# A graph layer by eight relation weights made once instead of mixed sums, with the check and two loads of the first stage moved

## The chip, the cores and the metric

The kernel runs on one core of a Trainium2 chip. The metric is the device time of one execution in microseconds (us); the time before is the median of three runs. One more execution was profiled, and every row below comes from that one.

The engines have short names here: PE is TensorE (PEld its weight loads), DVE is VectorE, ACT is ScalarE, POOL is GpSimd, SP is SyncE. SP, ACT and POOL issue DMA transfers; the row gathers (indirect DMAs) are POOL's.

## The reference

A graph of 6250 nodes with 256 values each and 206250 edges of 8 types goes through two relational graph layers, a matrix chosen by the type of each node, and a routed block of 8 experts of which each node uses 2. Cut to what matters:

```python
def _rgcn_conv(x, edge_index, edge_type, basis, comp, root, bias):
    W = jnp.einsum('rb,bde->rde', comp, basis)        # 8 relations from 4 bases
    h = jnp.einsum('nd,rde->nre', x, W)
    msg = h[src, edge_type]
    seg = dst * R + edge_type
    sums = jax.ops.segment_sum(msg, seg, num_segments=n * R)
    cnt = jax.ops.segment_sum(ones, seg, num_segments=n * R)
    mean = sums / jnp.maximum(cnt, 1.0)[:, None]
    return mean.reshape(n, R, -1).sum(axis=1) + x @ root + bias
...
h = relu(_rgcn_conv(layernorm(x), ..., basis0, comp0, root0, bias0))
h = relu(_rgcn_conv(h, ..., basis1, comp1, root1, bias1))
x = x + (h @ lin_w[type] + lin_b[type])
xn = layernorm(layernorm(x)) * gamma + beta           # then 8 experts, the best 2 of each node
x = x + sum over e of weight_e * (gelu(xn @ W1[e] + b1[e]) @ W2[e] + b2[e])
```

All is float32. The kernel keeps a node's row as three bfloat16 parts whose sum is the float32 value.

## The kernel before

**Stages.** The first stage (to about 122 us) normalizes the nodes in 7 groups of 7 x 128, splits them into three bfloat16 parts, stores these rows as table 0 in DRAM (one store a group, L386 in `store_group`), turns the nodes into `featT`, and makes the tables of edges: the source rows of each tile of 128 edges and their targets. At its end DVE checks that the tables hold every edge (`check_tables`, L943 to L963); its outcome, `general_known`, decides between the fast path and a general one, and all engines wait for it.

**Layer 0** goes over 98 blocks of 64 nodes, two blocks to a pair (49 pairs). A block has 17 or 18 tiles of edges. For each tile POOL issues one gather of 128 rows (L625) into one of 18 places of `slot`; PE multiplies them with one-hot matrices (`one_hots`, DVE, L1072), one product with ones for the counts (L1455) and six for the sums (L1459), into the PSUM banks `C` and `S`. POOL may reuse three places when PE has worked off the tiles in them (`used`), so POOL can be up to a block ahead of PE. When a block is summed, `scale` on DVE takes the reciprocal of the counts (L1089, L1090) and writes the means to `scaled` (L1097); PE may not start on the next block before that.

The eight relations are not multiplied one by one. `mix_half` (L1043 to L1062) adds the eight means of each node with the coefficients `comp0` into four mixes, one for each basis: 32 DVE instructions for each of the two blocks of a pair. Their running sums lie in PSUM (`accumulated`, banks 6 and 7), only the last ones go to `mixed` in SBUF. Then `transform` on PE (L1477) multiplies the four mixes with the four bases and adds the root product: for each half of the outputs, 2 halves of the inputs times (1 root + 4 bases), 20 products in all. ACT applies the relu (L765), PE turns the result (`turn`, L1500), multiplies it with the second root (L1506) and makes the bias of the node's type (L1510, into the upper half of bank 5). `save` on DVE copies the root product to `featT`, after it has waited for that product and for the bias, makes the parts, and adds the bias; `publish` on ACT stores the rows to table 1 (L777). Layer 1 gathers from table 1, so its first gather waits until the last rows of layer 0 have landed.

**Order.** PE runs in layer 0: block 2p, `transform` of pair p-1, block 2p+1, `turn` of pair p-1. DVE runs in a pair: `scale` of the first block, one-hots, `mix_half`, `scale` of the second block, `save` of the pair before, `mix_half`, one-hots, `bias_mask`. Before the first block DVE splits the second biases of the experts (`split_b2`).

**Layer 1** has the same gathers (49 pairs), mixes on DVE with both inputs in SBUF (`mix_bases`, L1036), and between them the experts of the pairs before.

**SP in the first stage** loads groups, stores groups, loads the small weights: 9 copies of the second biases `b2` (L414, 8 KB each), `br`, `Wr`, then `basis0` (L419, 1024 KB), then stores the edge tables (L424 to L426), stores group 2, loads group 6, and stores the groups 3 to 6 as they come; then it loads the indices of the first two blocks (L466 to L468) and `lin_w` (L488, 1280 KB). The groups 4 to 6 of ACT and POOL wait for the store two groups before, whose place they write.

## Time and profile before

| | us |
|---|---|
| median of 3 runs | 4497.84 |
| lowest, highest | 4496.26, 4507.66 |
| the profiled execution, its own time | 4496.87 |
| its span, first to last instruction | 4494.1 |
| PE busy | 3618.3 (81%) |
| DVE busy | 3421.2 (76%) |
| POOL busy | 3236.8 (72%) |
| mean granted clock of PE, as a share of full speed | 0.788 |

Busy shares are averages over the stages: the first stage to 122 us, layer 0 to 2260 us, then layer 1 with the experts. In layer 0 PE has a mean granted clock of about 0.6 of full speed; in layer 1 it is at full clock. What is worth something in one stage may be worth nothing in another, so the rows below are taken by stage.

### The profile page before, as it was taken

The page shows a single profiled execution, that of the slowest core. Times are in us where ns is not written, and L with a number is a line of the kernel's source. Part 1 is how long each engine was busy: PE and PEld are TensorE (multiplying, and loading weights), DVE is VectorE, ACT ScalarE, POOL GpSimd, SP SyncE. Part 2 cuts the span into 40 slices and gives each one's busy share as a digit, 9 for nine tenths or more (in the row PEclk, how much of TensorE's full clock was granted, in tenths as well). Part 3 has the DMA queues.
Part 4 walks back from the last instruction along what each step waited for, and adds up shares of the span by engine and source line. Part 5 has one row for each costly group of instructions (what it writes and reads, how often), then busy time and mean ns, then how long its engine had stood idle before and what let it go on. Part 6 is the DMA issues. An engine that isn't in the chain of part 4 may idle for free.

```text
span 4494.1 us, 123763 instructions
## 1 busy us (share of the span) xinstructions
PE 3618.3 (81%) x37972; PEld 3178.6 (71%) x37973; DVE 3421.2 (76%) x10154; ACT 884.9 (20%) x2488; POOL 3236.8 (72%) x3388
## 2 busy tenths in 40 slices
PE   2566676666666666666549999999999999999999
PEld 2355555555555555555438999999999999999998
DVE  6688888888888888888737777676777767677674
ACT  5000000000000000000003333333333333333333
POOL 1677777777777777777567777777777777777771
PEclk6565665665656656666569999999999999999999
DMA  7666655555565665555456666665666666666661
GB/s 222 180 195 199 175 170 170 166 170 170 167 171 167 169 170 166 170 169 168 134 166 177 173 173 173 173 175 171 176 173 172 173 174 177 173 174 173 173 174 29
DMA packets 359133, 763.03 MB, mean 170 GB/s; under 512 B 130168, under 2 KB 182237, under 8 KB 358786
## 3 DMA queue, kind: packets, MB, share of 16 engines
q0 software_dynamic: 215360, 663.86, 51.5%
q1 hardware_dynamic: 129509, 81.69, 6.9%
q10 hardware_dynamic: 14112, 16.06, 1.0%
q14 instruction: 129, 1.05, 0.1%
q8 instruction: 23, 0.38, 0.0%
HBM read 725.56 MB, written 35.78 MB: 169 GB/s over the span
## 4 chain that ended last, share of the span: by engine, by line
PE 56%; POOL 16%; issue 14%; DMA 10%; DVE 2%; SPq 1%; ACT 1%; POOLq 0%; DVEq 0%; ACTq 0%
POOL slot L625 16%; PE bank L1546 15%; PE bank L1559 15%; PE bank L1459 9%; PE bank L1491 7%; DMA slot<-table,idx 7%; PE bank L1521 3%; PE bank L1455 2%; PE bank L1522 2%; DMA off<-off_d 2%; PE bank L1487 1%; SPq L467 0%; SPq L466 0%; PE bank L1536 0%; DVE inv L1090 0%
## 5 line engine op out<-in xcount | busy, mean ns | idle before, releaser
L625 POOL DMA_INDIRECT slot<-table,idx x3354 | 3214.8, 958 | 1080.2 <-issue 994.6
L1459 PE MATMUL bank<-hot,slot 128*128 (+1 forms) x21168 | 1144.0, 203 | 64.8 <-DMA slot<-table,idx 55.4
L1459 PEld LDWEIGHTS bank<-hot,slot 128*128 128x128 bf16 x21168 | 923.0, 104 | 129.2 <-issue 70.6
L1455 PE MATMUL bank<-hot,ones_b 128*128 x1764 | 387.3, 220 | 685.3 <-DMA slot<-table,idx 376.0
L1455 PEld LDWEIGHTS bank<-hot,ones_b 128*128 128x128 bf16 x1764 | 180.5, 102 | 945.9 <-issue 930.8
L1546 PE MATMUL bank<-root_sb,ffn_w 128*128 128x128 f32 x6272 | 772.6, 278 | 0.0
L1559 PE MATMUL bank<-ffn_w,act 128*128 128x256 f32 x3136 | 759.8, 385 | 1.3 <-DVE root_sb L1193 1.1
L1546 PEld LDWEIGHTS bank<-root_sb,ffn_w 128*128 128x128 f32 x6272 | 740.7, 192 | 8.0
L1057 DVE SCALAR_TENSOR_TENSOR bank<-scaled,small,bank 128x128 f32<-128x128 f32 x2352 | 665.1, 351 | 20.8
L1559 PEld LDWEIGHTS bank<-ffn_w,act 128*128 128x128 f32 x3136 | 564.7, 190 | 63.1 <-issue 1.4
L1036 DVE SCALAR_TENSOR_TENSOR mixed<-scaled,comp_sb,mixed 128x256 f32<-128x256 f32 x1372 | 573.7, 480 | 10.5
L793 ACT ACTIVATE act<-bank,small 128x128 f32<-128x128 f32 x1568 | 445.9, 368 | 589.3 <-PE bank L1546 559.8
L1491 PE MATMUL bank<-mixed,basis_sb 128*128 128x128 f32 x3136 | 472.0, 310 | 0.0
L1491 PEld LDWEIGHTS bank<-mixed,basis_sb 128*128 128x128 f32 x3136 | 451.7, 227 | 0.2
L1097 DVE TENSOR_TENSOR scaled<-bank,inv 128x512 f32<-128x512 f32 x392 | 378.6, 1042 | 77.2 <-PE bank L1459 48.9
L1090 DVE RECIPROCAL inv<-inv 128x512 f32<-128x512 f32 x98 | 328.6, 3353 | 3.3
L1072 DVE TENSOR_SCALAR hot<-iota_b,rel 128x56 bf16<-128x56 bf16 x1872 | 283.7, 257 | 3.6 <-issue 2.0
L1089 DVE TENSOR_SCALAR inv<-bank 128x512 f32<-128x512 f32 x98 | 67.7, 691 | 281.4 <-PE bank L1459 281.4
L765 ACT ACTIVATE hcur<-bank,small 128x128 f32<-128x128 f32 x98 | 30.6, 363 | 1111.1 <-PE bank L1491 1019.7
L1193 DVE SCALAR_TENSOR_TENSOR root_sb<-bank,wfull,root_sb 128x256 f32<-128x256 f32 x343 | 165.6, 483 | 99.1 <-PE bank L1559 88.9
L1145 DVE SCALAR_TENSOR_TENSOR rest<-bank,tmask,rest 128x256 f32<-128x256 f32 x196 | 94.7, 483 | 115.0 <-PE bank L1522 115.0
L772 ACT ACTIVATE parts<-bank 128x256 bf16<-128x256 f32 x49 | 18.8, 384 | 699.9 <-PE bank L1500 699.9
(169 smaller groups left out, 2563.9 us busy)
## 6 DMA issues: line engine op xcount, KB each, us to landing
slot<-table,idx POOLq DMA_INDIRECT x3354
inv<-inv_d SPq DMA_DIRECT2D x98, 256.0 KB
table<-ffn_w SPq DMA_DIRECT2D x7, 1344.0 KB, 6.5
table<-parts ACTq DMA_DIRECT2D x49, 192.0 KB
ffn_w<-in_L_ffn_W_dram SPq DMA_DIRECT2D x16, 512.0 KB, 5.6
typed_x_d<-zn ACTq DMA_DIRECT2D x49, 128.0 KB
zn<-in_x_dram SPq DMA_DIRECT2D x48, 128.0 KB
root_sb<-typed_x_d SPq DMA_DIRECT2D x48, 128.0 KB
```

Of the source, the lines that this page charges most:

```text
L625: gp.indirect_dma_start(out=slot[:, k, :], out_offset=None, in_=table[layer], in_offset=bass.IndirectOffsetOnAxis(ap=idx[:, h, k:k + 1], a ...
L793: last = sc.activation(act[:, e % 2, c, :], HP[e % 2][:, c * P:(c + 1) * P], ACT.Gelu, bias=b1_sb[:, e * HCH + c:e * HCH + c + 1])
L1036: ins = v.scalar_tensor_tensor(out=mixed[:, b, :, :], in0=scaled[:, at, :, r, :], scalar=s, in1=mixed[:, b, :, :], op0=ALU.mult, op1=ALU.add)
L1057: ins = v.scalar_tensor_tensor(out=to, in0=scaled[:, 0, :, r, nodes], scalar=s, in1=acc, op0=ALU.mult, op1=ALU.add)
L1072: last = v.tensor_scalar(hot[:, h, k, :], iota_b[:, :], rel[:, h, k:k + 1], None, ALU.is_equal)
L1090: ch.link(v.reciprocal(iv, iv))
L1097: last = v.tensor_tensor(scaled[:, at, k, :, h * BD:(h + 1) * BD].rearrange("p r n -> p n r"), S[k][:, :].rearrange("p (n r) -> p n r", r= ...
L1455: t.matmul(C[:, at], ones_b[:, :], oh, start=(k == 0), stop=(k == TILES - 1), skip_group_check=True)
L1459: last = t.matmul(S[f][:, at], slot[:, k, q * D + f * P:q * D + (f + 1) * P], oh, start=(k == 0 and q == 0), stop=(k == TILES - 1 and q == ...
L1491: last = t.matmul(T[:, o_ * P:(o_ + 1) * P], basis_sb[:, b, k, o_ * P:(o_ + 1) * P], mixed[:, b, k, :], start=(layer == 1 and n == 1), sto ...
L1546: last = t.matmul(HP[e % 2][:, c * P:(c + 1) * P], w1_sb[:, e, k, c * P:(c + 1) * P], xnT[:, k, :], start=(k == 0), stop=(k == HALVES - 1))
L1559: last = t.matmul(YP[e % 2][:, 0:D], act[:, e % 2, c, :], w2_sb[:, e, c, :], start=(c == 0), stop=(c == HCH - 1))
```

## The change

Layer 0 no longer mixes means. Once, before the first block is scaled, DVE makes the eight weights W[r] = sum over b of comp[r, b] * basis[b] (`make_relations`, 32 instructions of 128x512). Four of them go to `basis_sb`, two to the memory of `mixed` and two to that of `act`, which layer 0 does not need otherwise; the bases themselves are loaded to the memory of `lin_w`, which comes only after them (in layer 0, after the ninth pair). `transform` multiplies the means in `scaled` with the eight weights: 2 halves times 2 halves times (1 root + 8 relations), 36 products. `scaled` is used in two copies in turn. `mix_half` and its sums in PSUM are gone; the bias of a type goes to bank 6, and `save` waits for it only at its end.

In the first stage the check is cut in three (`mark_edges`, `count_edges`, `choose_path`), the store of the last group goes in two transfers (`store_last`: the first two parts of each row, then the third), the nine loads of `b2` come after the stores, and `split_b2` after the first pair.

```diff
+        w_lo = basis_sb
+        w_mid = mixed[:, :, :, :].rearrange("p b k n -> p (b k n)").rearrange("p (r k d) -> p r k d", r=2, k=HALVES)
+        w_hi = act[:, :, :, :].rearrange("p a c n -> p (a c n)").rearrange("p (r k d) -> p r k d", r=2, k=HALVES)
+        def relation(r, k, cols):
+            if r < 4:
+                return w_lo[:, r, k, cols]
+            return (w_mid if r < 6 else w_hi)[:, r % 2, k, cols]
+        basis0_sb = linw_sb[:, 0:NBASIS, :, :]
...
+            def store_last(i, g):
+                sp.wait_ge(g_hi, g + 1)
+                sp.wait_ge(g_mid, g + 1)
+                sp.dma_start(tab_g[g][:, :, 0:2 * D],
+                             gparts[i][:, :, 0:2, :].rearrange("p t q d -> p t (q d)")).then_inc(g_out[i], 16)
+                sp.wait_ge(g_lo, g + 1)
+                sp.dma_start(tab_g[g][:, :, 2 * D:3 * D], gparts[i][:, :, 2, :]).then_inc(g_out[i], 16)
...
-            for j in range(PARTS):
-                for i in range(PARTS):
-                    at = j * 32 + i * EXPERTS
-                    sp.dma_start(b2_sb[at:at + EXPERTS, :], b2).then_inc(weights_in, 16)
...
-            sp.wait_ge(srcs_out, 32)
-            sp.dma_start(basis_sb[:, :, :, :].rearrange("p b k e -> p (b k) e"),
+            sp.wait_ge(start_ready, 1)
+            sp.dma_start(basis0_sb.rearrange("p b k e -> p (b k) e"),
                          basis0.rearrange("b (k p) e -> p (b k) e", p=P)).then_inc(basis_in[0], 16)
...
-            for g in range(3, GROUPS):
+            for g in range(3, GROUPS - 1):
                 store_group(g % 2, g)
+            store_last(0, GROUPS - 1)
...
+            def make_relations():
+                dve.wait_ge(basis_in[0], 16)
+                for b in range(NBASIS):
+                    for r in range(R):
+                        s = comp_sb[0][:, r * NBASIS + b:r * NBASIS + b + 1]
+                        w = relation(r, slice(0, HALVES), slice(0, D))
+                        if b == 0:
+                            ins = v.tensor_scalar(w, basis0_sb[:, b, :, :], s, None, ALU.mult)
+                        else:
+                            ins = v.scalar_tensor_tensor(out=w, in0=basis0_sb[:, b, :, :], scalar=s, in1=w,
+                                                         op0=ALU.mult, op1=ALU.add)
...
+                ins.then_inc(relations_ready, 1)
...
             def save(p):
                 dve.wait_ge(root_ps, p + 1)
-                dve.wait_ge(bias_ps, p + 1)
...
-                v.tensor_tensor(zn[:, :], BIAS, zn[:, :], ALU.add).then_inc(bias_added, 1)
+                dve.wait_ge(bias_ps, p + 1)
+                v.tensor_tensor(zn[:, :], YP[0][:, 0:D], zn[:, :], ALU.add).then_inc(bias_added, 1)
...
                 def body(p, more=True):
                     scale(0, 0, p, p)
                     if more:
                         one_hots(0, p + 1)
-                    mix_half(p, 0)
                     scale(0, 1, p, p)
-                    if more:
-                        save(p - 1)
-                    mix_half(p, 1)
+                    save(p - 1)
...
             def transform(layer, G, p):
-                pe.wait_ge(mixed_ready, G + 1)
                 if layer == 0:
+                    pe.wait_ge(relations_ready, 1)
+                    pe.wait_ge(sc_ready, p * 2 + (START + 2))
                     pe.wait_ge(relu_done, START + p)
...
+                    for o_ in range(HALVES):
+                        cols = slice(o_ * P, (o_ + 1) * P)
+                        for k in range(HALVES):
+                            t.matmul(T[:, cols], root_sb[:, 0, k, cols], featT[:, k, bass.ds(p * P, P)],
+                                     start=(k == 0), stop=False)
+                            for r in range(R):
+                                last = t.matmul(T[:, cols], relation(r, k, cols), scaled[:, at, k, r, :],
+                                                start=False, stop=(k == HALVES - 1 and r == R - 1))
```

DVE, the end of the first stage, from the rest of group 5 (L883 before, L901 in the change) on; `slot<-scaled` and `found<-slot` are the check, `grstd` is the scale of a group. Before:

```order
L883 TENSOR_TENSOR ffn_w<-ffn_w 128x1792
L891 TENSOR_TENSOR ffn_w<-ffn_w 128x7x256
L883 TENSOR_TENSOR ffn_w<-ffn_w 128x1792
L887 CAST ffn_w<-ffn_w 128x7x256
L891 TENSOR_TENSOR ffn_w<-ffn_w 128x7x256
L944 TENSOR_SCALAR slot<-scaled 128x1764
L945 SCALAR_TENSOR_TENSOR slot<-scaled,slot 128x1764
L947 COPY zn<-slot 128x98
L948 TENSOR_REDUCE found<-slot 128x1
L950 TENSOR_TENSOR found<-found,short 98x1
```

and in the change:

```order
L901 TENSOR_TENSOR ffn_w<-ffn_w 128x1792
L909 TENSOR_TENSOR ffn_w<-ffn_w 128x7x256
L968 TENSOR_REDUCE found<-slot 128x1
L970 TENSOR_TENSOR found<-found,short 98x1
L901 TENSOR_TENSOR ffn_w<-ffn_w 128x1792
L905 CAST ffn_w<-ffn_w 128x7x256
L909 TENSOR_TENSOR ffn_w<-ffn_w 128x7x256
```

The reduction and its subtraction stand before the rest of the last group now, and the first three operations of the check further up, between the low part of group 3 and the scale of group 5.

PE, the transform of a pair in layer 0 (the general path's copy, which has the same products), its first half of the outputs. Before:

```order
L1487 ISA
L1487 MATMUL bank2<-featT,root_sb 128x128
L1491 MATMUL bank2<-mixed,basis_sb 128x128 x4
L1487 ISA
L1487 MATMUL bank2<-featT,root_sb 128x128
L1491 MATMUL bank2<-mixed,basis_sb 128x128 x4
```

and its second half in the change:

```order
L1504 MATMUL bank2<-featT,root_sb 128x128
L1507 MATMUL bank2<-scaled,basis_sb 128x128 x4
L1507 MATMUL bank2<-scaled,mixed 128x128 x2
L1507 MATMUL bank2<-scaled,act 128x128 x2
L1504 MATMUL bank2<-featT,root_sb 128x128
L1507 MATMUL bank2<-scaled,basis_sb 128x128 x4
L1507 MATMUL bank2<-scaled,mixed 128x128 x2
L1507 MATMUL bank2<-scaled,act 128x128 x2
```

For each root product eight others follow in place of four; in the first half of the change each of them has a small instruction ahead of it that sets the address of its copy of `scaled`.

## Rows read from the trace of the kernel before

**Rows 1.** Groups of instructions from 121 to 2225 us: the gathers.

```profile
L625 POOL DMA_INDIRECT slot<-table,idx x1677 | 1588.9, 947 | 531.2 <-issue 494.6 <-PE bank L1459 21.0 <-DMA off<-off_d 15.5
```

**Rows 2.** Timeline of POOL: start, us, engine, line, operation, count, [idle before, releaser].

```profile
122.32 0.98 POOL L625 DMA_INDIRECT slot<-table,idx  x1 [20.51 <-issue]
...
999.08 0.95 POOL L625 DMA_INDIRECT slot<-table,idx  x1 [0.30 <-issue]
...
2220.95 0.95 POOL L625 DMA_INDIRECT slot<-table,idx  x1 [0.30 <-issue]
2260.21 0.94 POOL L625 DMA_INDIRECT slot<-table,idx  x1 [38.31 <-issue]
...
2311.54 1.21 POOL L625 DMA_INDIRECT slot<-table,idx  x1 [0.30 <-issue]
```

**Rows 3.** What POOL waited for, whole span: us in total, times, longest.

```profile
POOL slot L625 <- issue: 994.6, 3073, 38.3
POOL slot L625 <- PE bank L1459: 60.3, 198, 0.3
```

**Rows 4.** Stretches: length, busy time by engine (instructions), PE clock, DMA share, GB/s.

```profile
70.00:72.00 2.00, 0.00 (x0) 0.00 (x0) 1.96 (x4) 0.00 (x0) 0.38 (x1) 0.50 0.11 25
...
1000.00:1200.00 200.00, 136.31 (x1415) 110.26 (x1415) 170.49 (x522) 6.71 (x19) 151.25 (x161) 0.60 0.59 167
...
3000.00:3200.00 200.00, 200.00 (x2149) 186.35 (x2146) 146.31 (x414) 72.09 (x207) 152.37 (x157) 1.00 0.61 173
```

(The engines are PE, PEld, DVE, ACT and POOL, in this order.)

**Rows 5.** Timeline of SP's queue: the loads of the second biases.

```profile
68.24 3.03 SPq L414 DMA_DIRECT2D scaled<-in_L_ffn_b_dram  x9
```

**Rows 6.** Chain that ended last, first stage: start, us, what.

```profile
76.81 11.16 DMA table<-ffn_w
...
111.38 1.00 DVE slot L944
...
112.40 2.01 DVE slot L945
...
114.68 1.91 DVE found L948
...
119.41 0.31 DVE last_count L961
```

**Rows 7.** Timeline of DVE: four places.

```profile
89.97 0.20 DVE L874 RECIPROCAL grstd<-gvar 128x7 f32<-128x7 f32 x1 [5.80 <-ACT gvar L691]
...
105.24 2.02 DVE L883 TENSOR_TENSOR ffn_w<-ffn_w 128x1792 f32<-128x1792 f32 x1 [1.30 <-ACT ffn_w L707]
...
2253.84 0.42 DVE L1106 COPY featT<-bank 128x256 f32<-128x256 f32 x1 [0.86 <-PE bank L1510]
...
2310.65 8.50 DVE L1036 SCALAR_TENSOR_TENSOR mixed<-scaled,comp_sb,mixed 128x256 f32<-128x256 f32 x20
```

**Rows 8.** Source line L386 from 105 to 123 us: the last store.

```profile
L386 SPq DMA_DIRECT2D table<-ffn_w x1: 368/368/368, 111.5 to 111.5; - x1
...
DMA to landing us min/median/max: 5.2/5.2/5.2
```

**Rows 9.** Chain that ended last, around a transform of layer 0.

```profile
1003.82 1.71 PE bank L1491 x8
...
1008.32 0.89 PE bank L1491 x8
...
1010.13 0.20 PE bank L1455
```

**Rows 10.** Chain that ended last, between the two layers.

```profile
2232.85 1.90 DVE scaled L1097 x2
...
2244.10 0.80 PE bank L1487 x2
...
2250.05 0.91 PE bank L1491 x8
...
2255.66 3.48 DMA table<-parts
```

More of the change, by code:

```diff
@@ L38 @@
 GROUPS = PAIRS // GROUP
+STORES = (5, 3)
 PARTS = 3
@@ L485, in _ @@
             for i in range(2):
-                sp.wait_ge(g_out[i], 16 * (4 - i))
+                sp.wait_ge(g_out[i], 16 * STORES[i])
             sp.wait_ge(g_Tc, GROUPS)
-            sp.dma_start(linw_sb[:, :, :, :].rearrange("p t k d -> p (t k) d"),
-                         lin_w.rearrange("t (k p) d -> p (t k) d", p=P)).then_inc(ffn_in, 16)
+            for j in range(PARTS):
+                for i in range(PARTS):
+                    at = j * 32 + i * EXPERTS
+                    sp.dma_start(b2_sb[at:at + EXPERTS, :], b2).then_inc(b2_in, 16)
             def load_expert(e):
@@ L1040, in mix_bases @@
                 if last_ == MIXES:
-                    ins.then_inc(mixed_ready, 1)
-            def mix_half(p, h):
-                nodes = slice(h * BD, (h + 1) * BD)
-                dve.wait_ge(sc_ready, p * 2 + (START + 1 + h))
-                for j in range(MIXES):
-                    r, b = divmod(j, NBASIS)
-                    s = comp_sb[0][:, r * NBASIS + b:r * NBASIS + b + 1]
-                    acc = accumulated(b)[:, :, nodes]
-                    to = acc if r < R - 1 else mixed[:, b, :, nodes]
-                    if h == 0 and j == MIXES - NBASIS and (not isinstance(p, int) or p > 0):
-                        dve.wait_ge(tr_done, p)
-                    if r == 0:
-                        ins = v.tensor_scalar(to, scaled[:, 0, :, r, nodes], s, None, ALU.mult)
-                    else:
-                        ins = v.scalar_tensor_tensor(out=to, in0=scaled[:, 0, :, r, nodes],
-                                                     scalar=s, in1=acc, op0=ALU.mult, op1=ALU.add)
-                    if b == NBASIS - 1 and r < R - 1:
-                        ch.link(ins)
-                if h == 1:
                     ins.then_inc(mixed_ready, 1)
@@ L1085, in scale @@
                 summed(dve, G, h)
+                at = bass.ds(p & 1, 1) if layer == 0 and not isinstance(p, int) else slice(at, at + 1)
                 iv = inv[:, h, :]
@@ L1092, in scale @@
                     dve.wait_ge(inv_in[h], p * 16 + 16)
-                if h == 0:
-                    dve.wait_ge(mixed_ready, G if layer == 0 or isinstance(p, int) and p == 0 else G - 1)
+                if h == 0 and layer == 1:
+                    if isinstance(p, int) and p < 2:
+                        dve.wait_ge(tr_done, PAIRS)
+                    else:
+                        dve.wait_ge(mixed_ready, p - 1)
                 for k in range(HALVES):
                     last = v.tensor_tensor(
-                        scaled[:, at, k, :, h * BD:(h + 1) * BD].rearrange("p r n -> p n r"),
-                        S[k][:, :].rearrange("p (n r) -> p n r", r=R),
-                        iv.rearrange("p (n r) -> p n r", r=R), ALU.mult)
+                        scaled[:, at, k, :, h * BD:(h + 1) * BD].rearrange("p a r n -> p a n r"),
+                        S[k][:, :].rearrange("p (a n r) -> p a n r", a=1, r=R),
+                        iv.rearrange("p (a n r) -> p a n r", a=1, r=R), ALU.mult)
                 last.then_inc(sc_ready, 1)
@@ L1477, in transform @@
             def transform(layer, G, p):
-                pe.wait_ge(mixed_ready, G + 1)
                 if layer == 0:
+                    pe.wait_ge(relations_ready, 1)
+                    pe.wait_ge(sc_ready, p * 2 + (START + 2))
                     pe.wait_ge(relu_done, START + p)
-                elif not isinstance(p, int) or p > 1:
+                    at = slice(p & 1, (p & 1) + 1) if isinstance(p, int) else bass.ds(p & 1, 1)
+                    for o_ in range(HALVES):
[6 more added lines that the diff above has]
+                                                start=False, stop=(k == HALVES - 1 and r == R - 1))
+                    last.then_inc(tr_done, 1)
+                    return
+                pe.wait_ge(mixed_ready, p + 1)
+                if not isinstance(p, int) or p > 1:
                     pe.wait_ge(b2_added, p)
@@ L1485, in transform @@
                     for k in range(HALVES):
-                        if layer == 0:
-                            t.matmul(T[:, o_ * P:(o_ + 1) * P], root_sb[:, 0, k, o_ * P:(o_ + 1) * P],
-                                     featT[:, k, bass.ds(p * P, P)], start=(k == 0), stop=False)
                         for b in range(NBASIS):
@@ L1491, in transform @@
                             last = t.matmul(T[:, o_ * P:(o_ + 1) * P], basis_sb[:, b, k, o_ * P:(o_ + 1) * P],
-                                            mixed[:, b, k, :], start=(layer == 1 and n == 1),
+                                            mixed[:, b, k, :], start=(n == 1),
                                             stop=(n == NBASIS * HALVES))
```

41 lines of the change are left out of this document (23 added, 18 removed).

## The prediction

> **What bounds the kernel now.** I read four views in this order: the groups of instructions over layer 0, what POOL waited for, the busy time in stretches of each layer, and the chain that ended last at the two places where the stages meet.
>
> POOL issues the row gathers of L625, 1677 of them in layer 0 [rows 1]. The first starts at 122.32 us, the last at 2220.95, the first of layer 1 at 2260.21 [rows 2]: 1676 steps in 2098.63 us, 1.252 us each. A single undisturbed step is 0.95 us busy and 0.30 of issue, also 1.25 [rows 2]. The idle time of POOL is put down almost wholly to issue; what it waited for PE is 60.3 us in 198 times with 0.3 as the longest, no more than the usual gap [rows 3]. Layer 0 is therefore POOL's stream from first to last gather, and nothing else sets its length. PE is busy for 136 of 200 us there and DVE for 170 [rows 4]: both keep up with POOL. In layer 1 PE is busy for all of 200 us at full clock and POOL for 152 [rows 4]; that stage is PE's, and the change leaves its work as it is.
>
> So the big edit, 64 mixing instructions a pair taken off DVE, is off the path for 48 of 49 pairs. Time can move in three places: before the first gather, between the last gather of layer 0 and the first of layer 1, and in POOL's 1.252 us.
>
> **Part 1: the second biases loaded later.** SP issues the nine loads of L414 in 3.03 us from 68.24, and the basis load and the table stores only behind them [rows 5]. From 70 to 72 us the DMA engines are busy for 0.11 of the time [rows 4]: they wait for SP. What follows fills them. The store of group 2, issued at 76.81, takes 11.16 us to land [rows 6]; ACT waits for it, and DVE stands idle for 5.80 us for a root of ACT behind that, up to 89.97 [rows 7]. Without the nine loads the basis load starts 3.0 us sooner, and the queue ahead of that store is shorter by nearly as much. Bounds: 0 (the store's own data sets its landing) and 3.0; I take 2.5, since the engines were idle while SP was late.
>
> **Part 2: the check in pieces.** The chain before the first gather runs through the check on DVE: L944 at 111.38, then 2.01 and 1.91 and a short subtraction, up to 116.8, then small steps up to the decision at some 119.8 [rows 6]. The first operations (3.3 us) move ahead of the scale of group 5, where DVE is idle for 5.80 us [rows 7]; with part 1 some 3.3 of that are left, and the cover just holds. Without it up to 3.3 us would come back. The sum of 1.91 and its subtraction move ahead of the rest of group 6, where DVE is idle for 1.30 us [rows 7]: of 2.1 us 0.8 stay. So the decision is known 5.4 - 0.8 = 4.6 us sooner.
>
> **Part 3: the last store in two.** POOL waits for the last store before it reads the decision. The store was issued at 111.5 and took 5.2 us [rows 8], to 116.7; the later decision hid it. After part 2 the store is late: 116.7 + 0.8 = 117.5 against 115.2 for the decision. Now two thirds of the data leave some 2 us sooner, when DVE has the middle part, and one third at the end; with one more issue on SP I expect the last third to land 1 us sooner than the whole would, at 116.5. The gain is 119.8 - 116.5 = 3.3, with PE's first sums done early 3.5. Bounds: 2.3 (the store lands as before, 0.8 late) and 4.6 (the decision is last).
>
> Front in all: 6.0 us, from 2.3 to 7.6. The first gather starts at about 116.3.
>
> **Part 4: the eight relation weights, made once.** New on DVE before the first scale: 8 products and 24 product-sums of 128x512. The trace has the latter at 128x256 from SBUF to SBUF, 20 in 8.50 us, 0.425 each [rows 7], and at 1764 columns, 2.01 us [rows 6]: 1.05 ns a column, so 0.425 + 0.27 = 0.69 at 512. A product of 1764 columns takes 1.00 [rows 6]; at 512 I put it at 0.45. Together 3.6 + 16.6 = 20.2 us. DVE had a long idle stretch there, since the first block's 17 gathers take 21 us and their landing some more; two one-hots (36 instructions) stand ahead. An overrun of a us or two falls on POOL's lead (part 5). Cost on the path 0.
>
> Their price on POOL is another matter. Where DVE runs the mixes of L1036 (two inputs in SBUF, 2310.65 to 2319.15 [rows 7]), the gather at 2311.54 takes 1.21 us in place of 0.95 [rows 2]; in layer 0 before the mixes keep their sums in PSUM, and the gather at 999.08 has 0.95. At the least I count 0.4 us (that one gather's 0.26, and twice the length), at the most 0.26 on each of 13 gathers, 3.4. I take 1.5, paid once, on the stream that is the bound.
>
> **Part 5: the transform in layer 0.** It has 36 products in place of 20, each two instructions on PE: 72 in place of 40. It starts at 1003.03 (two root instructions, 0.79 us, ahead of the first row of [rows 9]), and the next block at 1010.13 [rows 9]. Eight instructions take 1.71 us near its start and 0.89 at its end [rows 9], 0.214 and 0.111 each: the granted clock was 1.2 GHz after a stretch with gaps and became 2.4 GHz while the transform ran. 32 more instructions after the rise cost 32 x 0.111 = 3.6 us. The next block then starts at about 1013.7. Who waits for it? Its first gather was issued at 999.08 [rows 2], and POOL needs its first three tiles back 17 steps later, at 1020.4. PE needs some 0.6 us a tile, so they are back at 1015.5, 4.9 us early. The block (17 tiles, 10.3 us) ends at 1024.0, near the landing of its last gather, so the lead isn't used up from pair to pair. Cost 0. DVE, with 64 instructions a pair fewer, gains nothing either: a scale already starts when its block ends.
>
> **Part 6: between the layers.** Here all of it is on the path, once. The last scale ends at 2234.75, DVE mixes for 9.2 us, PE runs the transform from 2244.10 to 2250.96, and the store of the new rows is issued at 2255.66 [rows 10]. Now the transform starts at about 2234.85, 9.25 us sooner, and lasts 6.86 + 3.55 = 10.4: gain 5.7. Bounds: slow to its end (72 x 0.214 = 15.4, gain 0.7), or fast all along (8.0, gain 8.1), since PE's idle time ahead of it is shorter. I take 5.7, by the rows of this same transform. And save() no longer waits for the bias product: the copy of L1106 waited 0.86 us for L1510 [rows 7]. Gain 0.8, from 0 to 0.9. Sum 6.5, from 0.7 to 9.0.
>
> **Sum.** 6.0 + 6.5 - 1.5 = 11.0 us. Against the profiled execution (4496.87 us, span 4494.1) that is 4485.9; it lies 1.0 below the median of 4497.84, so 4486.8 for the median. With all bounds on one side: 7.6 + 9.0 - 0.4 = 16.2 gained, 4481.6; on the other 2.3 + 0.7 - 3.4, nothing gained, 4498.2.
>
> [...]
>
> **The rivals.**
> 1. *Front or tail gains little*: the transform between the layers stays at 1.2 GHz (0.7 in place of 5.7), or the early stores land no sooner. 4491 to 4494. For it: at the tail PE starts slow. Against: the clock rises within the transform in [rows 9] and [rows 10].
> 2. *POOL is locked out while the relations are made* (slower). It decides where POOL loses more than the 12.5 gained elsewhere: at 24 x 0.69 = 16.6 us the kernel takes 4497.84 - 12.5 + 16.6 = 4502. Against: a single 0.26 us in [rows 2], under 20 such instructions.
> 3. *PE becomes the bound of layer 0*: the longer transform stays at 1.2 GHz. A pair then costs 15.4 + 0.9 (gap) + 10.3 (block) + 7.1 (end of a block to the start of the next [rows 9]) + 10.3 = 44.0 us and not 42.6; 1.4 x 48 = 67 us, so 4554. It decides from a transform of 14 us on. Against: as for rival 1.
> 4. *Gathers become quicker with DVE relieved.* 0.01 us a gather would be 17 us, 4470. Against: the first gather of layer 1, far from any mix, takes 0.94 us, as one in the thick of layer 0 does [rows 2].
> 5. *Both ends gain more than I count*: 4482.
>
> **How the numbers follow.** Forecast, about 4487 (4482.5 to 4491): 0.62. Rival 1: 0.16. Rival 2: 0.04. Rival 3: 0.03. Rival 4: 0.02. Rival 5, under 4482.5: 0.13. A measurement of this kernel can tell about 0.3%, 13.5 us, from no change; that bound lies at 4484.3, close to the forecast. Of the forecast's 0.62 I count 0.11 beyond it; with rivals 4 and 5 faster has 0.26, slower (over 4511) 0.04, and the same 0.70. The range goes from 4477 (rival 5 and a few us of scatter; the three runs differ by 11) to 4500.
>
> **What would show it.** Right: the first gather at about 116; 1.252 us a gather in layer 0; a few gathers over 1.0 us between 121 and 141; transforms of 9.5 to 11 us; 32 to 33 us from the last gather of layer 0 to the first of layer 1, not 39.3; the same 2234 us from there to the end. Wrong: POOL waiting for PE in layer 0 for more than 0.3 us at a time; a first gather after 120; a transform without a fast part; layer 1 longer or shorter by over 3 us.

## The result, and the profile after

| | before | after |
|---|---|---|
| median (18 runs each), us | 4496.69 | 4488.70 |
| ratio, with its 95% interval | | 0.9982 (0.9976 to 0.9989) |
| profiled execution: span, us | 4494.1 | 4486.8 |
| first gather | 122.32 | 115.97 |
| first to last gather of layer 0 | 2098.63 | 2101.96 |
| last gather of layer 0 to the first of layer 1 | 39.26 | 33.77 |
| from there to the end | 2233.89 | 2235.12 |

The forecast was 4486.8, within 0.3% of before; the time is 1.9 us above it, and the change is worth 8.0 us by the medians, where 11.0 was forecast. The stages give the span's 7.3: 6.35 gained, 3.33 lost, 5.49 gained, 1.23 lost. One of the 18 runs of each kernel was far slower (4886.92 and 9847.38 us) and moves neither median.

The timeline of POOL in the changed kernel, which answers to [rows 2] (start, us, engine, line, operation, count, idle before and releaser):

```profile
115.97 0.98 POOL L643 DMA_INDIRECT slot<-table,idx  x1 [16.46 <-issue]
...
118.53 0.95 POOL L643 DMA_INDIRECT slot<-table,idx  x1 [0.31 <-issue]
119.78 1.27 POOL L643 DMA_INDIRECT slot<-table,idx  x1 [0.30 <-issue]
121.35 1.28 POOL L643 DMA_INDIRECT slot<-table,idx  x1 [0.30 <-issue]
122.94 1.18 POOL L643 DMA_INDIRECT slot<-table,idx  x1 [0.30 <-issue]
124.42 1.02 POOL L643 DMA_INDIRECT slot<-table,idx  x1 [0.30 <-issue]
...
2217.93 0.95 POOL L643 DMA_INDIRECT slot<-table,idx  x1 [0.30 <-issue]
2251.70 0.94 POOL L643 DMA_INDIRECT slot<-table,idx  x1 [32.82 <-issue]
```

The first and the last two rows are the borders of the table above. The rows between are the start of layer 0: three gathers of 1.2 to 1.3 us, where [rows 2] have 0.95.

The timeline of DVE in the same stretch, the groups of `make_relations` and what follows:

```profile
119.23 1.70 DVE L1057 TENSOR_SCALAR basis_sb<-linw_sb,small 128x512 f32<-128x512 f32 x4
...
122.55 2.74 DVE L1059 SCALAR_TENSOR_TENSOR basis_sb<-linw_sb,small,basis_sb 128x512 f32<-128x512 f32 x4
...
143.18 0.69 DVE L1109 TENSOR_SCALAR inv<-bank 128x512 f32<-128x512 f32 x1 [4.40 <-PE bank L1477]
```

A product takes 0.43 us and a product-sum 0.69. The eight products run from 119.23 to 122.51, over the first two of the three long gathers; the third starts 0.4 us behind them, under the first product-sums. DVE then waits 4.40 us for PE, so the 19.5 us of relations are covered, as forecast.

What POOL waited for, and two of the stretches, which answer to [rows 3] and [rows 4] (in the second block: busy time of PE, PEld, DVE, ACT and POOL, then clock, DMA share, GB/s):

```profile
POOL slot L643 <- issue: 970.8, 3026, 32.8
POOL slot L643 <- PE bank L1477: 77.1, 253, 0.3
```

```profile
1000.00:1200.00 200.00, 153.32 (x1578) 127.39 (x1576) 89.59 (x229) 7.12 (x20) 151.55 (x160) 0.65 0.59 167
3000.00:3200.00 200.00, 200.00 (x2153) 186.61 (x2152) 149.80 (x416) 73.37 (x211) 152.17 (x157) 1.00 0.62 175
```

POOL still waits for PE by no more than its usual 0.3 us gap. DVE falls from 170 to 90 of 200 us and PE rises from 136 to 153, and POOL's stream does not move: the big edit is off the path.

The chain that ended last, in the first stage and between the layers, which answers to [rows 6, 8, 10] (start, us, what), and a row of SP's queue from there:

```profile
75.67 9.93 DMA table<-ffn_w
...
101.64 1.91 DVE found L968
...
109.85 3.69 DMA table<-ffn_w
...
2232.93 3.15 PE bank L1507 x16
...
2240.33 1.80 PE bank L1507 x16
...
2246.03 4.61 DMA table<-parts
```

```profile
2242.14 0.39 SPq L541 DMA_DIRECT2D basis_sb<-in_L_gnn_basis_dram  x1
```

The store of group 2 lands in 9.93 us in place of 11.16, the sum of the check (`found`) lies 13 us further up, and the chain ends through the store of the last third and no longer through the decision. Between the layers 16 instructions (eight products) take 3.15 us at the start and 1.80 at the end: the clock is granted at 1.2 GHz from 2232.3 to 2235.7 and at 2.4 from there on. The last store takes 4.61 us, against 3.48 in [rows 10], with the load of the second bases issued 3.9 us ahead of it.

### The profile page after: what moved, and what is told of

Same layout as the page of the kernel before. It is cut to its first block, busy times and chain, and to the rows that moved or that the text cites. A ratio compares the mean times of both kernels' runs of the same rounds, so it can differ in the third digit from the quotient of the medians.

```text
span 4486.8 us, 123997 instructions
## 1 busy us (share of the span) xinstructions
PE 3789.1 (84%) x39540; PEld 3353.5 (75%) x39541; DVE 2570.1 (57%) x7050; ACT 884.6 (20%) x2488; POOL 3241.5 (72%) x3388
## 4 chain that ended last, share of the span: by engine, by line
PE 67%; issue 12%; POOL 9%; DMA 6%; DVE 4%; SPq 0%; ACT 0%; POOLq 0%; DVEq 0%; ACTq 0%
PE bank L1574 16%; PE bank L1587 15%; PE bank L1477 12%; POOL slot L643 9%; PE bank L1507 8%; PE bank L1473 4%; DMA slot<-table,idx 4%; PE bank L1519 4%; PE bank L1549 3%; PE bank L1550 2%; DVE inv L1110 2%; PE bank L1504 1%; DMA off<-off_d 1%; DVE scaled L1119 1%; DMA table<-ffn_w 0%
## 5 line engine op out<-in xcount | busy, mean ns | idle before, releaser
L1119 DVE TENSOR_TENSOR scaled<-bank,inv 128x512 f32<-128x512 f32 (+1 forms) x392 | 378.8, 1042 | 90.8 <-PE bank L1477 48.7
L1507 PE MATMUL bank<-scaled,basis_sb 128*128 (+1 forms) x1568 | 256.0, 317 | 0.0
L1507 PEld LDWEIGHTS bank<-scaled,basis_sb 128*128 128x128 f32 x1568 | 241.7, 235 | 0.0
L1519 PE MATMUL bank<-mixed,basis_sb 128*128 128x128 f32 x1568 | 188.7, 279 | 0.0
L1519 PEld LDWEIGHTS bank<-mixed,basis_sb 128*128 128x128 f32 x1568 | 180.6, 193 | 0.0
```

The costliest lines, as they stand in the source:

```text
L1119: last = v.tensor_tensor(scaled[:, at, k, :, h * BD:(h + 1) * BD].rearrange("p a r n -> p a n r"), S[k][:, :].rearrange("p (a n r) -> p a ...
L1507: last = t.matmul(T[:, cols], relation(r, k, cols), scaled[:, at, k, r, :], start=False, stop=(k == HALVES - 1 and r == R - 1))
L1519: last = t.matmul(T[:, o_ * P:(o_ + 1) * P], basis_sb[:, b, k, o_ * P:(o_ + 1) * P], mixed[:, b, k, :], start=(n == 1), stop=(n == NBASIS ...
```

## The experiments

Each kernel is the changed kernel with one edit, if nothing else is said. They ran in three groups, each on one chip. On the chips of the second and third group a gather's step is 1.254 us and not 1.251, 5 us on layer 0, so times are compared inside a group and the rest by stages.

### The first stage

`e_front_only` is the kernel before with parts 1 to 3 alone; the mixes on DVE stay.

> The kernel before with the front alone: the check in three pieces, the last store in two transfers, the second biases loaded after the stores; layer 0 mixes as before. Theory (the parts add, and the front has nothing to do with the relations): first gather at 115 to 117 us in place of 122.3, layer 0 2098.6 us from its first to its last gather (no stretched gathers, since no relations are made), 39.3 us between the layers, some 6 us off the time. Rival (the front's gain came with the lighter layer 0, for instance from the removed mixes or the later load of lin_w): first gather at 119 or later.

Measured: first gather at 116.10, layer 0 2098.79, between the layers 39.77, layer 1 2238.92; 4495.49 us, before 4498.17. The front's gain is its own, and layer 0 keeps the length it had before (2098.63). Layer 1 shows 3.8 us more than in the changed kernel on identical work; over all kernels here it lies between 2233.9 and 2240.4, where the step is 1.251 us between 2233.9 and 2238.9. The first gather scatters too: in the ten kernels here with the whole front it starts between 114.7 and 116.7. A time to the end of one run is therefore worth little, and stages are compared below.

`e_b2_early` puts the nine loads back:

```diff
+            for j in range(PARTS):
+                for i in range(PARTS):
+                    at = j * 32 + i * EXPERTS
+                    sp.dma_start(b2_sb[at:at + EXPERTS, :], b2).then_inc(b2_in, 16)
             sp.dma_start(br_sb[:, :], br.partition_broadcast(P)).then_inc(weights_in, 16)
```

> The changed kernel with the nine loads of the second biases back at their old place ahead of the basis load. Theory (part 1 is worth 2.5 us): the store of group 2 takes 11 us or more to land and not 9.9, the first gather starts at about 118.5 in place of 116.0. Rival (the shift of 3 us on SP is mostly absorbed and the rest of the gain came from an earlier start by chance): first gather at 116 to 117.3, the store of group 2 between 10 and 11.5 us.

Its chain in the first stage:

```profile
76.16 12.00 DMA table<-ffn_w
```

The store of group 2 takes 12.00 us (11.16 before), and the first gather is at 118.55: 2.6 us later. Part 1 was put at 2.5. With the nine loads ahead that store lands at 88.0 and 88.2 (before and here), without them between 83.4 and 86.9 in the twelve other kernels, so the direction is clear; the size comes from one run and has the scatter of the front in it.

`e_check_whole` makes the whole check behind group 6 again:

```diff
-            mark_edges()
             group_scale(1, 5)
...
-            count_edges()
             group_rest(0, 6)
...
+            mark_edges()
+            count_edges()
             choose_path()
```

> The changed kernel with the check in one piece again, after the last group. Theory (the check is then last): DVE's last group ends 0.8 us sooner, the check adds its 5.4 us and PE's 0.7, the decision falls at about 117, first gather at 119.5 to 120.5. Rival (the last store's landing hides the check): first gather stays at 116.

Its chain ahead of the first gather:

```profile
113.65 2.00 DVE found L968
...
118.79 0.08 DVE general_i L985
...
121.39 0.73 POOL slot L643
```

First gather at 121.39, 5.4 us later, where 119.5 to 120.5 was expected; the check is at the end of the chain and the last store had landed at 114.0. Some 1.3 us of the 5.4 is not the check: DVE's last group ends at 110.34, where 0.8 less than the 109.85 of the changed kernel was expected, and the first store of the stage was already 2.3 us late.

`e_store_whole` stores the last group in one transfer:

```diff
-            store_last(0, GROUPS - 1)
+            store_group(0, GROUPS - 1)
```

> The changed kernel with the last store in one transfer. Theory (the last store's landing is what POOL waits for now): issued at about 109.9, it takes 5.2 us as before in place of the 3.7 us of the last third, so the first gather starts at about 117.5, 1.5 us later than with two transfers. My forecast had 1.0. Rival (the decision or the index loads are last anyway): first gather at 116.0 to 116.3.

Its store was issued at 110.25, took 5.14 us, and the first gather came at 117.82. Of the 1.85 us 0.40 is a later issue, which is scatter, and 1.45 the two transfers; the last third takes 3.7 us in every kernel that has it.

### What the relations cost POOL

The gathers of `e_store_whole` show what the changed kernel had not shown (timeline of POOL):

```profile
119.10 0.96 POOL L643 DMA_INDIRECT slot<-table,idx  x1 [0.30 <-issue]
120.37 3.95 POOL L643 DMA_INDIRECT slot<-table,idx  x1 [0.31 <-issue]
124.63 1.19 POOL L643 DMA_INDIRECT slot<-table,idx  x1 [0.30 <-issue]
```

One gather stands still until DVE's eight products (120.96 to 124.20) are over. Over the first 20 steps that costs 4.4 us and not 2.0. Of nine kernels that make the relations on DVE in SBUF, four lose 2.0 us: the changed kernel, `e_b2_early`, `e_tail_halves` and `e_basis_late`; and five 4.3 to 4.4: `e_check_whole`, `e_store_whole`, `e_bias_first`, `e_tr16` and `e_tr24`. In the first four a gather had started 0.70 to 0.76 us before the products did, in the other five 0.49 to 0.62. So 0.1 us in where the gather stands goes with 2.4 us of loss. No run moved it on purpose.

`e_rel_psum` keeps the running sums in four PSUM banks, four relations at a time:

```diff
+                sums = [bank[i][:, :].rearrange("p (k d) -> p k d", k=HALVES) for i in (2, 3, 5, 6)]
+                for first in (0, 4):
...
+                            acc = sums[r - first]
+                            w = acc if b < NBASIS - 1 else relation(r, slice(0, HALVES), slice(0, D))
```

> The changed kernel, but the running sums of the relations lie in four PSUM banks; only the finished weights go to SBUF. Same 32 operations, same results. Theory (gathers are stretched because VectorE's operations work on SBUF alone, product-sums with two inputs there, products with input and output there): the gathers between 120 and 140 us keep 0.95 us, layer 0 takes 2099 to 2099.7 us in place of 2101.96, DVE needs the same 20 us. Rival (any long VectorE work in that stretch, or the memory traffic of the start, stretches them): the 2.5 us of excess stay.

Its gathers under the products (timeline of POOL):

```profile
120.48 0.95 POOL L643 DMA_INDIRECT slot<-table,idx  x1 [0.31 <-issue]
121.74 0.95 POOL L643 DMA_INDIRECT slot<-table,idx  x1 [0.30 <-issue]
122.99 0.95 POOL L643 DMA_INDIRECT slot<-table,idx  x1 [0.30 <-issue]
```

Nothing is left of it: 0.07 us in 20 steps. Layer 0 is 2104.72 us, and 5 less for the chip 2099.7, the upper end of what was expected. In this run and in `e_three` a gather had started 0.70 us before DVE's row, where the others lose 2.0; that PSUM also saves the 4.3 at the shorter distance was not seen. DVE takes 22.1 us in place of 19.5 and is ready when PE has summed the block (the scale has no idle time ahead of it).

`e_prod_act` has ACT make the eight products, DVE the 24 product-sums:

```diff
+            for r in range(R):
+                last = sc.activation(relation(r, slice(0, HALVES), slice(0, D)), basis0_sb[:, 0, :, :],
+                                     ACT.Identity, bias=zero_col[:, :], scale=comp_sb[0][:, r * NBASIS:r * NBASIS + 1])
+            last.then_inc(products_ready, 1)
```

> The changed kernel with one edit: the eight products of the relations (basis 0 times a coefficient, 128x512 each) are made by ACT, from some 116 us on, and DVE makes only the 24 product-sums. All work is still done. The first 20 gathers showed two patterns in the runs so far: 2.0 us above 0.95 each (the two or three gathers beside the products about 0.3 longer) or 4.3 to 4.4 us (one gather of 4.2 us that covers all of the products' 3.4 us). My theory: the products on DVE, a form with one input in SBUF, hold POOL off, and the product-sums cost only some 0.07 us a gather. It expects no gather over 1.2 us among the first 20, and 1.0 to 1.4 us above 0.95 each in all. Rival: the start of DVE's long row of instructions is what hits, whichever kind they are; it expects one or two gathers of 1.27 or one of 4 us beside the first product-sums, 2.0 or 4.3 us as before. ACT's eight products should take 3 to 6 us, before or beside the first gathers, and the product-sums 24 x 0.69 = 16.6 us. Time as the changed kernel's, 1 to 3 us less.

Its timelines of POOL and of DVE:

```profile
117.35 0.96 POOL L646 DMA_INDIRECT slot<-table,idx  x1 [0.30 <-issue]
118.62 5.57 POOL L646 DMA_INDIRECT slot<-table,idx  x1 [0.30 <-issue]
124.49 1.14 POOL L646 DMA_INDIRECT slot<-table,idx  x1 [0.30 <-issue]
```

```profile
117.97 2.73 DVE L1065 SCALAR_TENSOR_TENSOR basis_sb<-linw_sb,small,basis_sb 128x512 f32<-128x512 f32 x4
120.62 1.40 DVE L1065 SCALAR_TENSOR_TENSOR mixed<-linw_sb,small,mixed 128x512 f32<-128x512 f32 x2
121.94 1.40 DVE L1065 SCALAR_TENSOR_TENSOR act<-linw_sb,small,act 128x512 f32<-128x512 f32 x2
123.38 2.74 DVE L1065 SCALAR_TENSOR_TENSOR basis_sb<-linw_sb,small,basis_sb 128x512 f32<-128x512 f32 x4
```

My theory fell, and the rival held: it is not the kind of instruction. ACT made the products from 104.0 to 109.7, ahead of the first gather. With none of them on DVE the first eight product-sums hold one gather for 5.57 us, 5.5 us in 20 steps, more than ever, and layer 0 (2109.00) is 2.5 us longer than in `e_basis_late`, not shorter. What the nine others and this one have in common is the first row of eight instructions of 128x512 without a gap, SBUF to SBUF; the held gather ends 0.1 to 0.8 us behind that row, so its length sets the price (3.3 us of products, 5.4 of product-sums). The distances of the nine don't carry over: here the row starts 0.62 us after a gather that takes its usual 0.96, and the one held starts 0.65 us into the row. The later rows, separated by 0.03 us, stretch a gather only from 0.95 to 1.02, now and then to 1.15. Nor does every first row do it: the mixes of layer 1, rows such as 4 and then 20 instructions of 128x256 from SBUF to SBUF, never stretch a gather beyond 1.26 in any run. What sets this one row apart isn't shown.

### How long a transform may be

`e_tr24` and `e_tr16` add 24 or 16 products to each transform of layer 0 but the last, into a bank that nothing reads:

```diff
+                    if not isinstance(p, int):
+                        for i in range(24):
+                            t.matmul(bank[7][:, 0:P], relation(i % R, i // R % HALVES, slice(0, P)),
+                                     scaled[:, at, i // R % HALVES, i % R, :], start=(i == 0), stop=(i == 24 - 1))
```

> The changed kernel with 24 further products (48 instructions) in every transform of layer 0 but the last, into an unused bank; they add work and leave the result as it is. The transform with them lasts about 10.3 + 48 x 0.111 = 15.6 us. Theory (PE's lead over POOL is some 4.9 us; from a transform of about 14 us on POOL waits): a pair costs 15.6 + 0.9 + 10.3 + 7.1 + 10.3 = 44.2 us in place of 42.9, layer 0 60 to 80 us longer. Rival (the places of slot hold more lead than I counted): layer 0 within 5 us of 2102.

> The changed kernel with 16 more products (32 instructions) on PE in each transform of a pair but the last, into a bank that nothing reads. A transform then takes some 9.9 + 32 x 0.111 = 13.5 us. The same with 24 more products (48 instructions, about 15.6 us) made layer 0 longer by 71 us. Rival 3 of the prediction put the threshold at 14 us: below it POOL's lead hides all of the transform. That theory expects layer 0 within 5 us of the 2102 to 2106 us that the other kernels show, and POOL waiting for PE by no more than a few us more than before. Rival: the threshold is not sharp, since some transforms are slower than others and what is lost in one pair isn't won back, or since POOL runs closer behind PE than I read: then 10 to 40 us more.

What POOL waited for PE in `e_tr24`, then in `e_tr16`:

```profile
POOL slot L643 <- PE bank L1477: 166.8, 324, 2.4
```

```profile
POOL slot L643 <- PE bank L1477: 106.2, 294, 1.5
```

Layer 0 is 2176.36 and 2124.72 us. The first is 67.8 more than `e_bias_first` of the same group, which has the same cost of relations: rival 3 had 67. The second is 16 more than `e_basis_late` of its group, after 2.4 for the relations are taken off. I had expected nothing of `e_tr16`, and the rival's 10 to 40 held. By single transforms it reads plainly (48 each, from the same traces):

| transform, us | `e_tr16`: how many | lost by POOL in that pair, mean |
|---|---|---|
| under 13.5 | 16 | 0.00 |
| 13.5 to 14.0 | 7 | 0.11 |
| 14.0 to 14.5 | 16 | 0.47 |
| 14.5 to 14.7 | 9 | 1.03 |
| `e_tr24`: 15.0 to 16.0 | 47 | 1.4 |

Of the 23 transforms under 14.0 us 22 cost nothing, and one of 13.94 cost 0.76; from 14.0 on nearly all cost something. The threshold lies where rival 3 had it, at some 14 us. What I missed was that transforms of one kernel differ by 1.6 us, by where the clock rises. In the changed kernel they take 9.5 to 11.1, at least 2.9 under it. One of them, timeline of PE, answering to [rows 9]:

```profile
999.18 1.92 PE L1507 MATMUL bank<-scaled,basis_sb 128*128 x8
...
1008.15 0.61 PE L1507 MATMUL bank<-scaled,mixed 128*128 x4
1008.60 0.61 PE L1507 MATMUL bank<-scaled,act 128*128 x4
1010.14 0.20 PE L1473 MATMUL bank<-hot,ones_b 128*128 x1 [0.93 <-issue]
```

### Between the layers

`e_bias_first` lets `save` wait for the bias product ahead of the copy to `featT` again:

```diff
                 dve.wait_ge(root_ps, p + 1)
+                dve.wait_ge(bias_ps, p + 1)
                 v.tensor_copy(featT[:, :, bass.ds(p * P, P)],
```

> The changed kernel with the wait of save() for the bias product back at its start. Theory (the bias product lies on the path between the layers): 0.6 us more there, 34.4 in place of 33.8, layer 0 as it is. Rival (the mask and the product are ready anyway, as the mask is made 3 us sooner now): 33.8.

From the relu to that copy 2.55 us, against 2.05: the wait is worth 0.5. Before it was 2.86. The other 0.3 is the mask of the types, which the bias product needs (timelines of DVE and PE in the kernel before):

```profile
2252.70 0.27 DVE L1118 TENSOR_SCALAR tmaskT<-ntrow,pid 5x128 f32<-5x128 int32 x1 [6.75 <-DMA ntrow<-in_node_type_dram]
2253.03 0.70 PE L1510 MATMUL bank<-linb_sb,tmaskT 128*128 128x256 f32 x2
```

There DVE makes the mask just ahead of the product, which starts 0.06 us behind it; here the mask is made at 2247.68, 4 us before it is needed. Between the layers this kernel takes 35.20 us, where 34.4 was expected and `e_rel_psum`, of its group, takes 33.99: besides the 0.5 its transform is 0.8 us longer (10.74 against 9.90), as the clock rises later in it.

`e_tail_halves` splits the last transform by the two blocks of the pair, so that the first half of the nodes could be done while DVE scales the second:

```diff
-            transform(0, PAIRS - 1, PAIRS - 1)
+            transform_by_halves(PAIRS - 1)
             turn(PAIRS - 1)
```

> The changed kernel with the last transform of layer 0 done in two halves of 64 nodes, the first one while DVE still scales the second. Theory (between the layers everything of PE's transform after the last scale is on the path, at 0.111 us an instruction of 128 columns): after the scale 72 instructions of 64 columns are left, 4 to 5 us in place of 9.9, less what the first half overruns (it starts after the turn, 3 us ahead of the scale's end): 31 to 32 us between the layers in place of 33.8. Rival (an instruction of 64 columns costs nearly as much as one of 128, so twice as many eat the gain): 33.8 or more.

The start and a late piece of that transform (timeline of PE):

```profile
2234.21 1.92 PE L1537 MATMUL bank<-scaled,basis_sb 128*128 128x64 f32 x8
...
2253.41 1.92 PE L1537 MATMUL bank<-scaled,basis_sb 128*128 128x64 f32 x8
```

Eight instructions of 64 columns take 1.92 us, no less than eight of 128 at that clock, and 19 us later still 1.92: all 144 ran at 1.2 GHz, 30.8 us in all, where with 128 columns the clock rose 2.6 to 5.9 us into each of the changed kernel's 49 transforms. The tail grew to 52.15, so the rival held, and by far more than it said.

`e_basis_late` holds the load of the second bases back until the last rows have landed:

```diff
             sp.wait_ge(tr_done, PAIRS)
+            sp.wait_ge(parts_out, 16 * PAIRS)
             sp.dma_start(basis_sb[:, :, :, :].rearrange("p b k e -> p (b k) e"),
```

> The changed kernel with one edit: SP issues the load of the second bases (1024 KB, between the layers) only when the last rows of table 1 have landed. All work is done. In the changed kernel the store of those rows is issued 3.9 us behind that load and the first gather of layer 1 follows 5.4 to 5.7 us after the issue; in the kernel before the load leads by 4.6 us and it was 4.55. My theory: the store shares the DMA engines with the load; it expects 4.0 to 4.6 us from the issue to the first gather, and so 1.0 to 1.5 us less between the layers, 32.3 to 32.8 from the last gather to the first of layer 1. Rival: the landing of a store scatters by a us by itself, and the step stays at 5.4 or more. The load has 40 us until layer 1 first multiplies by the bases, so layer 1 should last what it did, 2235 to 2239 us. Time 1 us less than the changed kernel's, which the timed rounds can't tell.

The last store in its chain:

```profile
2250.41 1.99 DMA table<-parts
```

The store lands in 1.99 us (1.90 in `e_three`, which has the same edit), against 4.61 in the changed kernel and 3.48 before, whose load also ran into it. From its issue to the first gather 3.06 us; between the layers 31.82; layer 1 unchanged at 2238.45. The theory's direction held, its size of 1.0 to 1.5 was too small: 2.6.

`e_three` joins this with the sums in PSUM, and issues the root products of the last transform before the wait for the last scale:

```diff
+                for o_ in range(HALVES):
+                    cols = slice(o_ * P, (o_ + 1) * P)
+                    for k in range(HALVES):
+                        t.matmul(T[:, cols], root_sb[:, 0, k, cols], featT[:, k, p * P:(p + 1) * P],
+                                 start=(k == 0), stop=False, skip_group_check=True)
+                pe.wait_ge(sc_ready, p * 2 + (START + 2))
```

> A version meant to be better than the changed kernel, with three edits: the running sums of the relations lie in four PSUM banks (no port cost: 0.07 in place of 2.0 or 4.3 us over the first 20 gathers), the load of the second bases waits until the last rows of table 1 have landed (1.1 us), and in the last transform of layer 0 the four root products are issued before PE waits for the last scale (4 x 0.4 = 1.7 us at 1.2 GHz, at the most; less if the other products then run longer at the slow clock). All work is done. My theory: the three gains add up to 2.0 to 4.3 + 1.1 + 1.0 to 1.7, so 4 to 7 us less than the changed kernel, 11 to 15 less than the kernel before: ratio to it 0.9968 to 0.9976. From the last gather of layer 0 to the first of layer 1 31 to 32 us. Rival: at the clock's rise nothing is gained by the earlier products, since PE only rises after a run of work without gaps and the four products end before a gap: then the tail has 32.7.

The root products, and the first products behind the wait (timeline of PE), then all of these in the chain:

```profile
2230.05 1.54 PE L1536 MATMUL bank<-featT,root_sb 128*128 128x128 f32 x8
2232.98 1.16 PE L1543 MATMUL bank<-scaled,basis_sb 128*128 128x128 f32 x8 [1.39 <-DVE scaled L1125]
```

```profile
2232.98 7.43 PE bank L1543 x64
```

4488.79 us against 4507.74 for the kernel before on that chip, a ratio of 0.9955 (0.9942 to 0.9969), and 6.4 less than `e_basis_late` in the same group. I had put it at 11 to 15 us less than before, and it is 19: between the layers it takes 28.45 us, not 31 to 32, and the rest I can't place, since the kernel before was not profiled on that chip. The root products follow the turn of the pair before without a gap and shorten PE's idle time ahead of the other products from 2.7 us to 1.4. The clock goes to 2.4 GHz at 2231.1, while they run, and stays there, so the 64 instructions behind the wait (32 products) run fast from their first. In `e_basis_late` it rose only 4.9 us into the transform. The transform ends 7.5 us behind the last scale in place of 10.7 there, and of 9.9 to 10.9 in the nine other kernels with this transform; the root products themselves are some 1.5 of these 3.2. The rival's 32.7 fell. But it is one run: in the changed kernel the clock had risen at 2228.8, during the turn, and fell at 2232.3, as the transform began after 3.0 us without work. How reliably the earlier products hold the clock isn't shown.

But this kernel changes part of the computation, which was not meant: in the last pair the first half of the outputs loses its root product (the output is off by 0.031, relative). It opens two sums in one bank, and the second `start` takes the first one's state away; so I explain it, the output alone doesn't show which half. The Trainium skill (PSUM — Partial Sum Buffer, The four PSUM rules) says just this: two accumulation groups open in the same bank can't both clear it at their start. So the time shows what the early work is worth, and is not a version to use. Opening only the first sum ahead of the wait wasn't tried.

## Why the prediction was right, point by point

- **Front**, forecast 6.0, measured 6.35. Taken out singly, the loads of `b2` are worth 2.6 (2.5 forecast), the two transfers 1.45 (1.0 forecast), and the check's place 5.4, of which some 1.3 is a stage that ran late in that run (4.6 forecast). These don't add up to 6.35, since the check and the last store hide each other. The order was read rightly: with all three, the last store ends the chain. Each size is from one run, and the first gather scatters over 2 us.
- **Relations on the path**, forecast 0: DVE's 19.5 us (20.2 forecast) leave it 4.40 us idle. **Their price on POOL** was the term of wrong size: 1.5 forecast with 3.4 as the bound, 2.0 measured here, 4.3 in five other runs and 5.5 with another first row. I had priced each gather under the product-sums and none under the products; it is the first row of eight that costs. That it was 2.0 is luck: five of the nine kernels with these instructions lost 4.3, beyond my bound. My lower bound was also low by its own words, as twice 0.26 is 0.5 and not 0.4, and three more gathers in that stretch of layer 1 took 1.00 to 1.01. Rival 2 was right in kind, for one row instead of all. The Trainium skill (SBUF — State Buffer, Who interferes with whom) says that a VectorE instruction in a two-port mode shuts GpSimd out for its whole length, and that one with two inputs in SBUF does so only against a GpSimd instruction that reads SBUF. The held gathers of 3.85 to 5.57 us agree that POOL can be blocked entirely, and `e_rel_psum`, where none of the first 20 is stretched, agrees that it takes operands in SBUF; that each such instruction blocks is not what the later rows show.
- **Layer 0** lost 3.3 us and not 1.5. 1.8 of it is in the first 20 gathers. Behind them 8 gathers take over 1.0 us, where before there were 2, and 12 steps are over 1.29 us, 1.3 us in all. All eight stand beside the part of `save` on DVE that reads two operands in SBUF (at 1028.39, 1.12 us, for one); `e_three` has 15 such steps too, so the relations aren't the cause. That it is `save`, which stands elsewhere against the gathers now, is argued only.
- **The transform**, forecast 10.4 us, cost 0: 9.5 to 11.1 us and no wait of POOL over 0.3. The threshold of rival 3 held; the 4.9 us of lead in part 5 would have put it at 15.3, over a us too high.
- **Between the layers**, forecast 6.5, measured 5.5. The mixes and the longer transform: from 16.20 to 10.00 us, 6.2 (5.7 forecast). `save`: 0.8, as forecast, though only 0.5 is the wait that the edit moved, and 0.3 the mask, which came late before. A term was missing: the last store takes 1.1 us longer, since the load of the second bases, which follows the transform, now starts closer to it. I had moved the wait's end and not asked what else SP issues at that signal. The last 0.4 us lies ahead of all this: from the last gather to the end of the last scale 14.2 us, before 13.8. In all 33.8 us, where I had written 32 to 33.
- **Layer 1**, forecast unchanged: 1.2 us more, within the 5.0 us by which it scatters at a step of 1.251 us.

The sum: -11.0 - 0.35 + 1.8 + 1.0 + 1.2 = -7.3, what the spans show.

## What to carry to other kernels

Count DMA issues with the signal they wait for: a load that isn't urgent and a store that is, released a few us apart, cost 2.6 us here, and one wait gives them back. Where one engine prepares something beside a stream of gathers of POOL, look for one gather held over the first long row of SBUF-to-SBUF instructions, 2.0 to 5.5 us here, or keep the running sums in PSUM. And where PE waits ahead of a long run of products on the path, give it work that is ready up to the wait: beside the work itself it can save the slow clock behind it, 3.2 us for 4 products in the one run that had it.

## What I had not expected of the hardware

- A row of eight DVE products that starts 0.49 to 0.62 us after a gather did holds it for 3.9 to 4.0 us in all; at 0.70 to 0.76 three gathers take 1.27, 1.28 and 1.18 (five kernels and four).
- float32 products with 64 columns take as long as with 128 at 1.2 GHz (0.214 us an instruction), and over 30.8 us of them without a gap the granted clock stayed at 1.2 GHz.
- The 1024 KB load more than doubles the landing of a store of 192 KB issued 3.9 us behind it: 4.61 us against 1.99. At 4.4 and 5.0 us behind it takes 4.13 and 3.59.
- A gather's step is 1.251 us on one chip and 1.254 on two others: 5 us in layer 0, more than half of what this change is worth.
